# Sharing eight PSUM banks differently in an attention loop: four for maxima, two and a half for scores

## What was changed

- The maxima get a fourth bank: they rotate over banks 0, 1, 2 and 6, and each waits for the fourth maximum before it rather than the third. The rotation of maxima and scores starts anew with each head.
- The context sums move from bank 6 to bank 5, the third score bank. So the first score that uses bank 5 (j = 2) waits for the copy of the last head's context sums, and the first value product waits until the twelfth of the 14 exponentials is done, where it waited for the second.
- The turn of head n+1 stands in front of all scores of head n (u = 0, was u = 1) and is written to bank 6 at column 0; the fourth maximum (j = 3) waits until it is copied. ScalarE copies it before the first exponential (was behind the fourth).
- The four narrow output products leave the place at u = 5 and stand between the last score and the first value product.
- In the last stage the gates' rows of images 0, 1 and 2 go to banks 6, 5, 6 (were 5, 6, 5), and one wait there is for one copy more.

```diff
@@ -275,16 +275,18 @@
             return FIRST_RING[m] if m < 2 else LATER_RING[m % 2]
 
 
-        SCORE_BANK, CTX_BANK, OUT_BANK = 3, 6, 7
-
-
-        MAX_ROWS, FIRST_ROWS = (CTX_BANK, HALF), (XV_BANK, 0)
-        TURN_AT, OUT_AT = 1, (3, 5)
+        MAX_BANKS, SCORE_BANK, OUT_BANK = (0, 1, 2, 6), 3, 7
+        CTX_AT = 2
+        CTX_BANK = SCORE_BANK + CTX_AT
+
+
+        MAX_ROWS, FIRST_ROWS = (MAX_BANKS[3], 0), (XV_BANK, 0)
+        OUT_AT = (3, 5)
 
 
         EARLY, LAST = range(B - 1), B - 1
         FIRST_ROUND = MOE1 + 2
-        LAST_BANK, ROWS_BANKS = 4, (5, 6, 5, 4)
+        LAST_BANK, ROWS_BANKS = 4, (6, 5, 6, 4)
         MOE1_BANKS = (7, 6)
         AHEAD = 6
         TANH_AT = 15
@@ -337,11 +339,19 @@
 
             return ct * len(EARLY) + b if b in EARLY else NGT * len(EARLY) + ct
 
-        def half_in_loop(s, u, c):
-
-            return HEAD_HALVES * s + 2 * u + c
-
-        def last_in_bank(j):
+        def max_bank(j):
+
+            return MAX_BANKS[j % len(MAX_BANKS)]
+
+        def last_max(j):
+
+            return 2 if j < 2 else 5 if j < 4 else 4
+
+        def score_bank(j):
+
+            return SCORE_BANK + j % RING
+
+        def last_score(j):
 
             return 2 if j < 2 else RING
 
@@ -653,14 +663,14 @@
             def exp_half(n, s, u, c):
                 scalar.wait_ge(st_full, HEAD_HALVES * n + 2 * u + c + 1)
                 nc.scalar.activation(PT[:, u, c * HALF:(c + 1) * HALF],
-                                     P[0:T, SCORE_BANK + half_in_loop(s, u, c) % RING, 0:HALF],
+                                     P[0:T, score_bank(2 * u + c), 0:HALF],
                                      ACT.Exp, scale=float(D) ** -0.5).then_inc(exp_done, 1)
 
             def context_out(n, first):
                 scalar.wait_ge(av_done, 7 * n + 7)
                 if not first:
                     scalar.wait_ge(proj_full, n)
-                nc.scalar.activation(CT[:, :], bank(6), ACT.Copy).then_inc(ctx_done, 1)
+                nc.scalar.activation(CT[:, :], bank(CTX_BANK), ACT.Copy).then_inc(ctx_done, 1)
 
             def half_distance(k):
 
@@ -671,11 +681,13 @@
             def four_heads(i, first=False, final=False):
                 for s in range(4):
                     n = 4 * i + s
+                    if not (final and s == 3):
+
+                        scalar.wait_ge(mrow_in[s], 32 * (i + 1))
+                        max_rows(i + (s == 3), (s + 1) % 4, MAX_ROWS)
                     for u in range(NT):
                         for c in range(2):
                             exp_half(n, s, u, c)
-                        if u == TURN_AT and not (final and s == 3):
-                            max_rows(i + (s == 3), (s + 1) % 4, MAX_ROWS)
                     if final and s == 2:
                         for b in EARLY:
                             scalar.wait_ge(centred, 4 * (MOE1 - GATE) + b + 1)
@@ -1102,25 +1114,25 @@
             def score_half(i, s, u, c, first):
 
                 k = HEAD_HALVES * (4 * i + s) + 2 * u + c
-                j = half_in_loop(s, u, c)
+                j = 2 * u + c
                 if u == 0 and c == 0:
                     pe.wait_ge(mrow_in[s], 32 * (i + 1))
-                if not (first and j < RING):
-                    pe.wait_ge(exp_done, k - last_in_bank(j) + 1)
-                mm(P[0:T, SCORE_BANK + j % RING, 0:HALF], Ks[:, s, u * T:(u + 1) * T],
+                if j == CTX_AT and not (first and s == 0):
+                    pe.wait_ge(ctx_done, 4 * i + s)
+                elif not (first and s == 0 and j < RING):
+                    pe.wait_ge(exp_done, k - last_score(j) + 1)
+                mm(P[0:T, score_bank(j), 0:HALF], Ks[:, s, u * T:(u + 1) * T],
                    Qs[:, s, c * HALF:(c + 1) * HALF]).then_inc(st_full, 1)
 
-            def context_tile(i, s, u, first):
+            def context_tile(i, s, u):
 
                 n = 4 * i + s
                 if u == 0:
                     pe.wait_ge(value_in[s], 32 * (i + 1))
-                    if not first:
-                        pe.wait_ge(ctx_done, n)
-                    if not (isinstance(n, int) and n == NH - 1):
-
-                        pe.wait_ge(turn_done, n + 2)
-                pe.wait_ge(exp_done, HEAD_HALVES * n + 2 * u + 2)
+
+                    pe.wait_ge(exp_done, HEAD_HALVES * (n + 1) - RING + 1)
+                elif 2 * u + 2 > HEAD_HALVES - RING + 1:
+                    pe.wait_ge(exp_done, HEAD_HALVES * n + 2 * u + 2)
                 for h in range(2):
                     last = mm(P[h * D:(h + 1) * D, CTX_BANK, 0:HALF], XVs[:, s, u * D:(u + 1) * D], PT[:, u, h * HALF:(h + 1) * HALF],
                               u == 0, u == NT - 1, skip_group_check=True)
@@ -1138,9 +1150,13 @@
                         mm(P[0:T, OUT_BANK, 2 * k * W:2 * (k + 1) * W], CT[:, k * T:(k + 1) * T], VBs[:, s, :])
                 else:
                     mm(P[0:T, OUT_BANK, 4 * W:6 * W], CT[:, 2 * T:3 * T], VBs[:, s, :])
-                    for h in range(2):
-                        last = mm(P[h * D:h * D + REST, OUT_BANK, 6 * W:7 * W], CT[:, 3 * T:HALF], VBs[:, s, h * W:(h + 1) * W])
-                    last.then_inc(proj_full, 1)
+
+            def head_rest(s):
+
+                W = D + 1
+                for h in range(2):
+                    last = mm(P[h * D:h * D + REST, OUT_BANK, 6 * W:7 * W], CT[:, 3 * T:HALF], VBs[:, s, h * W:(h + 1) * W])
+                last.then_inc(proj_full, 1)
 
             def join(b, n):
 
@@ -1204,24 +1220,25 @@
                                 router(EARLY, 0)
                             elif u == 4:
                                 turn_router(EARLY, 1)
-                        if u == TURN_AT and not (final and s == 3):
-
-                            if not (first and s == 0):
-                                pe.wait_ge(ctx_done, 4 * i + s)
-                            pe.wait_ge(turn_done, 4 * i + s + 1)
+                        if u == 0 and not (final and s == 3):
                             max_turn(i + (s == 3), (s + 1) % 4, MAX_ROWS)
                         if u in OUT_AT and not (first and s == 0):
                             head_out(i if s else i - 1, (s - 1) % 4, first and s == 1, OUT_AT.index(u))
                         for c in range(2):
-                            j = half_in_loop(s, u, c)
+                            j = 2 * u + c
                             if more:
-                                max_half(*ahead, u, c, j % RING, last_in_bank(j))
+                                if j == 3:
+
+                                    pe.wait_ge(turn_done, 4 * i + s + 2)
+                                max_half(*ahead, u, c, max_bank(j), last_max(j))
                             score_half(i, s, u, c, first)
                     if final and s == 2:
                         for b in EARLY:
                             centre_rows(b, b)
+                    if not (first and s == 0):
+                        head_rest((s - 1) % 4)
                     for u in range(NT):
-                        context_tile(i, s, u, first and s == 0)
+                        context_tile(i, s, u)
                         if final and s == 2 and u == 2:
                             row_variances(EARLY, 0)
 
@@ -1298,6 +1315,7 @@
             hidden_layer(0)
             for half in range(2):
                 head_out(7, 3, False, half)
+            head_rest(3)
             hidden_layer(1)
             pe.wait_ge(gates_ready, 2)
             pe.wait_ge(sel1_ready, 2)
@@ -1317,7 +1335,7 @@
             for b in range(B):
                 sums = MOE1_BANKS[b % 2]
                 if b == 1:
-                    pe.wait_ge(turned_done, 2)
+                    pe.wait_ge(turned_done, 3)
                 if b >= 2:
                     pe.wait_ge(h_ready, 3 * B + b - 1)
                 for part in range(2):
@@ -1634,7 +1652,7 @@
                     if more:
                         for u in range(NT):
                             for c in range(2):
-                                row_max(*ahead, u, c, half_in_loop(s, u, c) % RING)
+                                row_max(*ahead, u, c, max_bank(2 * u + c))
                         minus_max(*ahead, 4 * i + s + 2)
                     if final and s == 2:
                         operands()
```

## The program it belongs to

```python
def _L1_attn_ref(x, Q, K, VO):
    d = x.shape[-1]
    q = jnp.einsum('btd,hrd->bhtr', x, Q)
    k = jnp.einsum('bud,hrd->bhur', x, K)
    scores = jnp.einsum('bhtr,bhur->bhtu', q, k) / sqrt(d)
    attn = jax.nn.softmax(scores, axis=-1)
    ctx = jnp.einsum('bhtu,bud->bhtd', attn, x)
    out = jnp.einsum('bhtd,hde->bte', ctx, VO)
    return out
```

## Where the time went without the edit

| | before |
|---|---|
| median of 3 runs | 596.64 us (596.01 to 597.66) |
| the profiled execution's own time | 596.15 us |
| its span in the profile | 594.3 us |
| TensorE products (PE), busy | 557.6 us, 94% |
| VectorE (DVE), busy | 376.3 us, 63% |
| ScalarE (ACT), busy | 336.8 us, 57% |
| GpSimd (POOL), busy | 81.6 us, 14% |
| share of the chain that ended last | PE 88%, ACT 3%, DVE 3%, DMA 2% |
| granted TensorE clock | 0.995 of full |

### Profiler output for the unedited kernel

How to read it: one execution, slowest core, us unless ns; L and a number is a source line. 1 busy time by engine, 2 the same in 40 slices (tenths; PEclk the granted TensorE clock), 3 DMA queues, 4 the chain that set the end, 5 groups by cost and what they waited for, 6 DMA issues and landing times.

```text
span 594.3 us, 10411 instructions
## 1 busy us (share of the span) xinstructions
PE 557.6 (94%) x3158; PEld 325.1 (55%) x3158; DVE 376.3 (63%) x899; ACT 336.8 (57%) x734; POOL 81.6 (14%) x97
## 2 busy tenths in 40 slices
PE   0899899999999999999999999999999999998993
PEld 0663334443457666666656656766666766543341
DVE  3946663235778767757767766776775777264471
ACT  0477756856666556546646645655654654757331
POOL 0000000004995110010010010011001001120000
PEclk9999999999999999999999999999999999999998
DMA  7600000004522332332232232233233230000015
GB/s 176 234 1 1 1 0 2 6 9 102 138 79 61 93 86 60 85 93 59 77 93 66 69 93 74 59 94 82 59 87 90 60 78 2 2 0 2 0 35 128
DMA packets 21986, 37.65 MB, mean 63 GB/s; under 512 B 5560, under 2 KB 15224, under 8 KB 21704
## 3 DMA queue, kind: packets, MB, share of 16 engines
q1 hardware_dynamic: 21606, 36.82, 24.0%
q10 hardware_dynamic: 354, 0.50, 0.4%
HBM read 6.07 MB, written 2.41 MB: 14 GB/s over the span
## 4 chain that ended last, share of the span: by engine, by line
PE 88%; ACT 3%; DVE 3%; DMA 2%; issue 1%; SPq 0%; DVEq 0%
PE P L775 86%; DMA X<-x 2%; DVE bst L1378 1%; DVE mx L1601 1%; PE P L1100 1%; PE P L1294 1%; SPq L399 0%; ACT L528 0%; ACT act L550 0%; DVE xn L1391 0%; ACT PT L655 0%; ACT g L701 0%; PE P L928 0%; DVE xhat L1450 0%; PE P L1083 0%
## 5 line engine op out<-in xcount | busy, mean ns | idle before, releaser
L1601 DVE TENSOR_REDUCE mx<-P 112x1 f32<-112x392 f32 x448 | 218.5, 557 | 93.2 <-PE P L775 89.3
L655 ACT ACTIVATE PT<-P 112x392 f32<-112x392 f32 x448 | 188.6, 495 | 26.6 <-PE P L775 25.4
L775 PE MATMUL P<-Ks,Qs 96*112 96x392 f32 x448 | 166.6, 377 | 0.7 <-ACT XV L623 0.6
L775 PE MATMUL P<-PT,XVs 112*64 112x392 f32 x896 | 154.8, 496 | 0.0
L775 PE MATMUL P<-Qs,Ks 98*112 98x392 f32 x448 | 153.0, 347 | 0.8 <-ACT PT L655 0.7
L775 PEld LDWEIGHTS P<-PT,XVs 112*64 112x64 f32 x896 | 61.4, 137 | 80.0 <-issue 74.2
L775 PEld LDWEIGHTS P<-Ks,Qs 96*112 96x112 f32 x448 | 77.4, 175 | 45.4 <-issue 18.8
L663 ACT ACTIVATE CT<-P 128x392 f32<-128x392 f32 x32 | 15.9, 498 | 128.0 <-PE P L775 128.0
L775 PEld LDWEIGHTS P<-Qs,Ks 98*112 98x112 f32 x448 | 78.5, 176 | 4.7 <-ACT PT L655 2.6
L753 POOL TENSOR_TENSOR OUT<-OUT,part 120x448 f32<-120x448 f32 x27 | 31.1, 1152 | 265.0 <-DVE part L1628 265.0
L775 PE MATMUL P<-VBs,CT 128*112 128x130 f32 (+1 forms) x320 | 39.9, 261 | 0.0
(11 more groups left out here) (197 smaller groups left out, 474.9 us busy)
## 6 DMA issues: line engine op xcount, KB each, us to landing
Qs<-QKH SPq DMA_DIRECT2D x64, 98.0 KB, 2.2
Ks<-QKH SPq DMA_DIRECT2D x64, 98.0 KB, 2.1
XVs<-XV SPq DMA_DIRECT2D x32, 196.0 KB, 2.5
Qs<-QKL SPq DMA_DIRECT2D x32, 98.0 KB, 2.1
Ks<-QKL SPq DMA_DIRECT2D x32, 98.0 KB, 2.1
X<-x SPq DMA_DIRECT2D x4, 588.0 KB
wa<-table_a SPq DMA_DIRECT2D x1, 2207.5 KB, 8.2
VBs<-VB SPq DMA_DIRECT2D x32, 65.0 KB, 2.2
```

The lines of the kernel that those rows point to most:

```text
L655: nc.scalar.activation(PT[:, u, c * HALF:(c + 1) * HALF], P[0:T, SCORE_BANK + half_in_loop(s, u, c) % RING, 0:HALF], ACT.Exp, scale=float( ...
L775: return nc.tensor.matmul(dst, lhsT, rhs, start=start, stop=stop, **more)
L1601: nc.vector.tensor_reduce(mx[:, s % 2, c, t:t + 1], bank(n)[0:T, :], AX.X, ALU.max)\
```

## Measured

The kernel now needs 2.3% less time.

| | before | after |
|---|---|---|
| median | 597.15 us (596.01 to 598.21, 4 runs) | 583.19 us (582.54 to 585.16, 4 runs) |
| ratio, 95% interval | | 0.9765 (0.9739 to 0.9792) |
| span in the profile | 594.3 us | 580.7 us |
| PE / DVE / ACT busy, us | 557.6 / 376.3 / 336.8 | 543.1 / 373.7 / 333.2 |
| one head, mean of 26 | 11.35 us | 10.81 us |

The kernel is 14.0 us faster. The forecast was 590.5 us with 584.5 to 597.0 as its range. One run of the kernel before, beside some of the experiments, took 642.8 us at a granted clock of 0.85; it is left out of every comparison.

A forecast was written before the change was run, and what follows sets the result against it. TensorE was taken as the bound, busy for all 11.35 us of a head. Gaps saving 0.3 to 0.4 us, less new waits, gave about 0.2 us per head, 32 times, 6 us: 590.5 us, range 584.5 to 597.0.

The forecast's parts named there:

- Four banks free TensorE from VectorE: Maxima in each head: weight loads no longer wait for a bank; of 0.20 us held, some 0.1 us shows.
- Narrow output products next to the value products: Second output step: one narrow-to-wide return less on TensorE, saving 0.1 to 0.2 us per head.
- The turn in front: Turn moved to where a narrow-to-wide gap of 0.61 us stands anyway: may save another 0.1 us per head.
- ScalarE copies the turned maxima first: Head start: exponentials begin 0.24 us later; scores 4, 5 and 8 wait 0.1 to 0.15 us in all.
- The third score bank waits for the context copy early enough: Scores: the third bank's wait for the context copy, done at 312.80, comes early enough.
- the first value product's wait is covered: Before the value products: the twelfth exponential ends about 0.3 us before the narrow output products do.
- The last stage has slack: End of the kernel: the last stage, like the stack loads, has slack; no cost booked.

The follow-up runs named there:

- both repaired: Changed kernel with the first head's turn at tile u = 2 and its copy behind the sixth exponential, last head's narrow products at u = 5: 580.93 us.
- the three-bank kernel: Kernel before with the turn in front and narrow products next to the value products, but three banks for maxima: 596.40 us, ratio 0.9996.

## Review

### Why the prediction was wrong

The forecast said faster, 590.5 us and at least 584.5; the kernel took 583.2. The direction and the gaps that close were named rightly, the size was not: it booked 0.2 us per head and the trace shows 0.54 (11.35 to 10.81 us). Two terms of its sum failed. It booked 0.1 to 0.15 us per head for exponentials that would start late behind ScalarE's copy, and they did not, but in one head of four. And it booked 0.1 to 0.2 us for the narrow output products, which brought 0.32. Without the first term the same sum gives 0.3 to 0.4 us per head, some 585.5 us. Point by point ("short reductions" are runs in which VectorE reduced only half of the columns of each maximum tile):

- *Four banks free TensorE from VectorE, some 0.1 us per head.* Nearly right in size: 0.13 us by the products' starts in the traces before and after, and 0.16 when the reductions alone were halved. But the forecast took it as one item of a sum, and it is also the condition of the rest. This is the main cause of the outcome: with turn and narrow products both moved but three banks left, the kernel took 596.4 us against 597.2 before, 11.25 us per head; with all parts 583.2 us, 10.81. With three banks and reductions of half the length it took 582.5 us (the kernel before 598.2 on that chip), 10.80 per head, so it is VectorE's pace that the bank hides; nothing else about the bank shows in the period.
- *Narrow output products next to the value products, 0.1 to 0.2 us.* Right in kind (one change of tile shape in and out less), mis-sized: 0.43 us leave the middle of the scores, 0.16 come back at the border, and the value products behind them get 0.05 us shorter (4.34 to 4.29 us), 0.32 in all, and 0.31 with short reductions. Leaving out half of these products in the middle saved nothing (592.1 against 591.9 us), so their price there does not go by their number.
- *The turn in front, 0.1 us.* Nearly right: 0.11 us less between the scores, 0.03 more in front of them, so 0.08; 0.06 by the period with short reductions.
- *ScalarE copies the turned maxima first, so the exponentials start 0.24 us later and scores wait 0.1 to 0.15 us per head.* This is the step that failed in kind. In three of four heads the first exponential starts 0.63 us behind the first maximum after the change, 0.65 before. It waits for the first score product (0.34 us long, started at 0.25 and 0.27 us), and the small copy fits ahead of it. The forecast booked the copy's 0.24 us as a delay without asking what the exponential waited for. In the fourth head it starts at 0.74 to 0.78 us, and that head takes 0.03 to 0.09 us more. The pace was too slow as well: 1.70 / 4 = 0.425 us divides a row by its four exponentials, but they overlap, and in the changed kernel they follow each other at 0.38 us, near TensorE's 0.36. With the turn put between the scores and its copy still first, the exponentials really started late, at 0.91 us; the head took 0.17 us more than in the change, some 0.1 of it for that.
- *The third score bank waits for the context copy early enough; the first value product's wait is covered.* Right: no such wait shows in the change. Where the narrow products no longer stood in between, the first value product came 0.06 us later in half of the heads; that it waits for the twelfth exponential there is likely, not shown.
- *The last stage has slack.* Wrong, and against the gain: the last head's narrow products hold VectorE's division and so its routing. Of the first head the forecast said nothing: the turn in front of it waits 1.8 us for its maxima, and in most profiles a stretch of lower granted clock (0.57) came behind the wait; which part of the loss is the clock's is not shown surely. Between the first and the last head's first value products 15.4 us were gained, although the last period got 0.3 us longer; 0.8 us were lost ahead of them (1.3 us in the attention's start, while the stages before it ran 0.5 us shorter in that profile) and 1.0 us behind; that leaves the 13.6 us by which the span fell. With both repaired the kernel took 580.9 us against 585.2 for the changed one on the same chip; the traces account for 2.6 us of that.

In numbers: 0.13 (bank) + 0.32 (narrow products) + 0.08 (turn) make 0.53 of the 0.54 us, where the forecast had 0.3 to 0.4 less 0.1 to 0.15.

What stays open: the bank part's worth by itself at full reductions was not measured cleanly in the period, since the place of the turn between the scores brought a wait of its own (11.38 us per head with it; 0.14 us were saved between the 4th and 6th score and 0.16 lost ahead of them). With the turn in front in both, the bank is worth 0.2 us per head (11.37 to 11.16), with the narrow products moved as well 0.44 (11.25 to 10.81). And what lowered the granted clock at the start of some profiles was not found.

### What to carry to other kernels

When a busy engine passes tiles to a slower one through a ring of buffers, gaps closed on the busy engine come back as waits of the ring; price a saving only after checking that the ring's consumer would still be ahead at the new pace, and look for the buffer first. Before booking a delay because an instruction was put ahead of another, look at what the second one waits for: its start follows the later of the two. And ask of every reordering in a loop what it does in the first and the last pass, where other work stands beside it.

### What the runs showed of the hardware

- A change of TensorE's tile shape has a price of its own: narrow products (56 columns of weights, halves at different output rows) in a run of wide ones cost 0.43 us per head, the same for two as for four; next to other narrow ones 0.16, and the value products behind them took 0.05 less. From the last value product (64 columns) to the first wide one it is 0.42 us, be that the turn or a maximum.
- The 14-column turn (112 rows) is followed by the next wide product after 0.03 us; between the scores it cost 0.11 us in all, behind the value products 0.03.
- Narrow products for the two output halves start 7 ns apart and overlap; 108 of them were busy 8.8 us, 54 of them 8.7.
- Rows overstate what an instruction takes from its engine: exponentials of 0.50 us follow each other at 0.38 us, reductions of 0.56 at 0.475, the copy of 0.24 is followed by an exponential after 0.16.
- The granted clock at one and the same place differed between profiles. Idle for 1.8 us there, TensorE got 0.57 from 165 to 169 us in the changed kernel, and 1.00 in the three-bank kernel with the same wait. With 0.6 us idle it stayed at 1.00 in eight profiles and fell to 0.6 in one.
